# Six of sixteen experts of tile 1 weighted in one VectorE operation and summed by GpSimd

**Profiler page.** The page is one execution under the profiler, slowest core; times in us unless marked ns, Lnnn a source line. Parts: engine busy times, 40 slices in busy tenths (PEclk is TensorE's granted clock), DMA queues, the critical chain, the costliest instruction groups (busy, mean ns, idle before and its releaser), DMA issues.

```text
span 277.4 us, 6496 instructions; the slowest of 8 cores (275.1 to 277.4 us)
## 1 busy us (share of the span) xinstructions
PE 260.2 (94%) x1837; PEld 196.0 (71%) x1837; DVE 211.3 (76%) x555; ACT 197.4 (71%) x470; POOL 149.3 (54%) x123
## 2 busy tenths in 40 slices
PE   7999798999999998989999898999999899999994
PEld 3743474546788766677788676987787597888784
DVE  0627768787878798997989988958875876578895
ACT  2576859999766557577977558987977249886760
POOL 2125115596676625705265237376867408999850
PEclk9999999999999999979999999999999999999999
DMA  6999400000000000000000000021101001900001
GB/s 191 262 343 331 158 0 2 0 1 4 1 2 0 4 1 0 4 0 2 2 1 4 0 2 1 4 77 40 38 22 22 2 0 31 231 9 1 2 38 38
DMA packets 3985, 12.99 MB, mean 47 GB/s; under 512 B 464, under 2 KB 864, under 8 KB 3440
## 3 DMA queue, kind: packets, MB, share of 16 engines
q1 hardware_dynamic: 3952, 12.59, 15.5%
HBM read 12.03 MB, written 0.56 MB: 45 GB/s over the span
## 4 chain that ended last, share of the span: by engine, by line
PE 69%; DVE 15%; issue 7%; ACT 6%; POOL 2%; DVEq 1%; ACTq 0%; POOLq 0%
PE ps L589 9%; PE ps L593 7%; PE ps L590 7%; PE ps L743 7%; PE ps L861 5%; PE ps L846 4%; PE ps L849 4%; PE ps L847 4%; PE ps L646 3%; PE ps L786 3%; ACT ex L936 3%; PE ps L693 3%; DVE x_at L1242 2%; PE ps L797 2%; PE ps L598 2%
## 5 line engine op out<-in xcount | busy, mean ns | idle before, releaser
L1363 POOL TENSOR_TENSOR work<-work 128x512 f32<-128x512 f32 x32 | 40.9, 1283 | 37.8 <-ACT work L982 37.7
L998 ACT ACTIVATE work<-ps 128x512 f32<-128x512 f32 x64 | 38.2, 598 | 9.2 <-PE ps L593 7.7
L1242 DVE SCALAR_TENSOR_TENSOR x_at<-ps,r,x_at 128x128 f32<-128x128 f32 x128 | 35.9, 343 | 4.4 <-PE ps L743 3.5
L743 PEld LDWEIGHTS ps<-w,work 128*128 128x128 f32 x256 | 33.2, 195 | 7.2 <-issue 5.5
L743 PE MATMUL ps<-w,work 128*128 128x128 f32 x256 | 35.6, 284 | 0.9 <-POOL work L1363 0.9
L517 POOL TENSOR_TENSOR s_lo<-work,s_hi 128x512 fp32r<-128x512 f32 x16 | 20.7, 1296 | 17.4 <-ACT s_hi L1003 14.6
L1252 DVE SCALAR_TENSOR_TENSOR work<-work,ps 128x512 f32<-128x512 f32 x32 | 21.4, 683 | 8.7 <-ACT work L998 8.5
L979 ACT ACTIVATE work<-work 128x512 f32<-128x512 f32 x32 | 20.3, 634 | 10.8 <-DVE work L1229 10.7
L1003 ACT ACTIVATE s_hi<-work 128x512 fp32r<-128x512 f32 x33 | 21.0, 637 | 9.0 <-PE ps L849 4.4
L1229 DVE TENSOR_SCALAR work<-ps,packed 128x512 f32<-128x512 f32 x32 | 23.6, 741 | 3.5 <-PE ps L593 3.5
L1260 DVE SCALAR_TENSOR_TENSOR work<-work,ps 128x512 f32<-128x512 f32 x32 | 21.5, 681 | 6.0 <-ACT work L998 4.4
(11 more groups left out here) (210 smaller groups left out, 667.1 us busy)
## 6 DMA issues: line engine op xcount, KB each, us to landing
work<-w SPq DMA_DIRECT2D x1, 2048.0 KB, 16.0
w_sb<-w SPq DMA_DIRECT2D x1, 2048.0 KB, 24.3
kp<-r_rows SPq DMA_DIRECT2D x7, 256.0 KB, 6.6
Cw<-r_rows SPq DMA_DIRECT2D x5, 256.0 KB, 4.5
work<-w10T SPq DMA_DIRECT2D x1, 1024.0 KB, 10.4
w<-w20T SPq DMA_DIRECT2D x1, 1024.0 KB, 18.1
ex<-qk SPq DMA_DIRECT2D x1, 512.0 KB, 4.0
ctx_t<-ctxT SPq DMA_DIRECT2D x2, 256.0 KB, 7.8
```

Of the source, the lines that this page charges most:

```text
L743: mm = pe.matmul(BANK[b][:, P * s:P * s + P], s0[:, j % 3, P * s:P * s + P], w20[:, j, :], start=True, stop=True, skip_group_check=True)
L998: act.activation(s1t[:, j % 6, :] if t else th1[:, j % 2, :], BANK[b], ACT.Tanh, scale=0.5).then_inc(th1_ready[t], 1)
L1242: ins = dve.scalar_tensor_tensor(out=x_at[t][:, s, :], in0=BANK[yb][:, P * s:P * s + P], scalar=r0[t][:, s, j:j + 1], in1=x_at[t][:, s, :] ...
L1363: pool.tensor_tensor(s0[:, j % 3, :], s0[:, j % 3, :], g0[:, j % 3, :], ALU.mult).then_inc(s0_ready[t], 1)
```

**Old kernel.**

| what | before |
|---|---|
| time, median of 3 runs | 279.16 us (279.05 to 280.54) |
| profiled execution, its own time | 278.94 us |
| span of its slowest core | 277.4 us |
| TensorE matmul busy | 260.2 us (94%) |
| VectorE busy | 211.3 us (76%) |
| ScalarE busy | 197.4 us (71%) |
| GpSimd busy | 149.3 us (54%) |
| chain that ended last, TensorE | 69% of the span |
| chain that ended last, VectorE | 15% of the span |

**Computes.**

```python
x = x + _L0_xattn_ref(_layernorm(x, axis=-1), ctx_1024, ...)
x = x + _L0_ffn_ref(_layernorm(x, axis=-1), ...)      # here
...
def _L0_ffn_ref(x, ...):                              # E = 16 experts, K = 4
    t = x * rsqrt(mean(x * x) + EPS) * scale
    ...                                               # route: softmax of the 4 largest of 16
    def step(acc, p):
        w1, b1, w2, b2, r = p
        h = jnp.einsum('bth,ih->bti', t, w1) + b1
        s = _swiglu(h)
        y = jnp.einsum('bti,hi->bth', s, w2) + b2
        return (acc + r[..., None] * y, None)
    ...
    return x + acc
```

**Change tried.** For tile 1, experts 1, 5, 7, 9, 11 and 13 are handled apart. VectorE multiplies the whole result of such an expert, 128 x 512 in PSUM, with the expert's weights, broadcast along the 128 columns of each quarter, into one of two SBUF buffers (the last two slots of `kp`), and frees the bank. GpSimd adds that buffer to the norm `z`, in place, and each buffer is used again once GpSimd has read it. The other ten experts go on as before into `x_at`, which for tile 1 no longer waits for GpSimd's addition of the norm: ahead of expert 14 VectorE adds `z`, with the six experts in it, to `x_at`. Tile 0 is computed as before. All four order tables are new, for the whole program.

```diff
+SHARED = ((), (1, 5, 7, 9, 11, 13))
+SHARED_SUM = E0 - 2
...
-MERGE = ("000000000000000000000101000000001000001000010000000011111101010111011222111111212222111112122222"
...
+MERGE = ("000000000000000000001000000100001000010000000010110110101010010221112112011111211122212221101122"
...
+        weighed = [kp[:, n, :].rearrange("p (s d) -> p s d", s=SUBS) for n in (6, 7)]
...
                 elif name == "acc0":
                     yb = banks_of("y0", j)[0]
-                    if j == 0:
-                        dve.wait_ge(x1z_ready[t], 1)
+                    before = max([i for i in range(j) if i not in SHARED[t]], default=None)
+                    if j in SHARED[t]:
+                        n = SHARED[t].index(j)
+                        wait_full(dve, yb, "y0", j, t)
+                        if n > 1:
+                            dve.wait_ge(summed[t], n - 1)
+                        elif t:
+                            dve.wait_ge(summed[0], len(SHARED[0]))
+                        dve.tensor_tensor(weighed[n % 2], BANK[yb].rearrange("p (s d) -> p s d", s=SUBS),
+                                          r0[t][:, :, j:j + 1].to_broadcast([P, SUBS, D]),
+                                          ALU.mult).then_inc(free[yb], 1)
+                        continue
+                    if j == 0:
+                        if not SHARED[t]:
+                            dve.wait_ge(x1z_ready[t], 1)
                         dve.wait_ge(route_ready[t], 1)
-                    elif j == BIASED:
+                    elif j >= BIASED > before:
                         wait_emptied(dve, banks_of("rb", 0)[0], "rb", 0, t)
                     else:
-                        wait_emptied(dve, banks_of("y0", j - 1)[0], "y0", j - 1, t)
+                        wait_emptied(dve, banks_of("y0", before)[0], "y0", before, t)
+                    if j == SHARED_SUM and SHARED[t]:
+                        dve.wait_ge(summed[t], len(SHARED[t]))
+                        dve.tensor_tensor(x_at[t][:, :, :], x_at[t][:, :, :], z[t][:, :, :],
+                                          ALU.add).then_inc(x1z_ready[t], 1)
+                        dve.wait_ge(x1z_ready[t], 1)
                     wait_full(dve, yb, "y0", j, t)
...
+                elif name == "acc0" and j in SHARED[t]:
+                    n = SHARED[t].index(j)
+                    if n:
+                        pool.wait_ge(summed[t], n)
+                    else:
+                        pool.wait_ge(z2_ready[t], 1)
+                    wait_emptied(pool, banks_of("y0", j)[0], "y0", j, t)
+                    pool.tensor_tensor(z[t][:, :, :], z[t][:, :, :], weighed[n % 2], ALU.add).then_inc(summed[t], 1)
-                elif name == "ln_apply" and j == 2:
+                elif name == "ln_apply" and j == 2 and not SHARED[t]:
```

More of the change, by code:

```diff
@@ L191 @@
            + [of(t, second_experts(t)) for t in range(TILES)] + [of(1, [("w21s", p) for p in range(SUBS)])])
-MERGE = ("000000000000000000000101000000001000001000010000000011111101010111011222111111212222111112122222"
[L195 to L198, removed]
-         "555555555555555555555555555555555555555555555555555555555555555555555555555555555555555555555555"
-         "555555545545555555555555555555555555555555555")
@@ L203 @@
[L203 to L209, removed]
@@ L212 @@
[L212 to L218, removed]
@@ L221 @@
[L221 to L227, removed]
+MERGE = ("000000000000000000001000000100001000010000000010110110101010010221112112011111211122212221101122"
+         "202111222222122222221212222212122222212222212626222226122222211202221021020110331033310333333333"
+         "030333333233363013300300313033330003330330330303003330333303333330130333330330301144044114440144"
+         "314410444444441444014440444414444444111444444444444444444444444444144444441444444414441441144414"
+         "444411444444444444114444444444444444444144444411444414444414414441511145555545555555551554555555"
+         "555555555555555555555555555555555555555555555555555555554555555555555555555555555555555545555555"
+         "555555555555555555555555555555555555555555555")
@@ new lines @@
+MERGE_VECTOR = ("000000000000000000000010000000000101001000000101101010001000101210011121112121111221121122221122"
+         "121222121222212222121221222221222222220122222201222112202222221112222212210313031313133303330333"
+         "033033663303333301303300003303333033330303333030333001010333333336033003334303333430144410144440"
+         "041404414144444414444144144441444444444144444444444444444444141444444444144444444411444444414414"
+         "441414444441444446444541144441444444444444444441444410444444141454111545155445554555555555551555"
+         "555555555555555555555555555555555555555555555555555555555555555555555555555555555555555555555555"
+         "555554555555555555555555555555455555555555555")
@@ new lines @@
+MERGE_SCALAR = ("000000000000000000001000000000001010000000010011011000001011010021111111101222111222121121121222"
+         "122212221122222222212212222212221222221221212121112222212212221100023033010103332333333232330303"
+         "320033333033020333330133003003003033333320330033330333330323303310300434101314413014443433404166"
+         "404414414433444414444044466444414441444444444444414414444444444141444444444144444441414444444441"
+         "441414444414444444444444414444441444414444444414441414441111414555445155455555545551555555555555"
+         "555555555555555555555554555555555555554555545555555555555555555555554555555555554555555555555555"
+         "555555555555555555555555555455555555555555555")
@@ new lines @@
+MERGE_GPSIMD = ("000000000000002000000100000000010010000111000001200010011010002011321111211122211021211110222011"
+         "212221212222212121222221212122222222121222022112402222122123120222422221033233333333334321004143"
+         "333100234344303334130330330130000030400132333334313040333043033301444033343333014343434043343033"
+         "134314463104044441644404446441134444444444444444444444444444114440444114444411041444164411414041"
+         "444414444444441411144044444444454441444445445444445541444544414541555555545455555454555555555555"
+         "555555555555545555555555555555154455555515555155555555555455555555155555455555555555555415555555"
+         "555555555555555555555555555555555555555155555")
@@ L458, in build_program @@
         x1z_ready = sems("x1z_ready")
+        summed = sems("summed")
         route_step = sems("route_step")
```

**Estimate beforehand.** TensorE was taken to bound the whole program, VectorE the start of tile 1's first feed-forward; about a third of 3.7 us, 1.2 us, comes through, the added 0.7 us covered: 279.2 - 1.2 = 278.0 us, between 275.8 and 280.4.

**After the run.** Run time went up by 1.0%.

| what | before | after |
|---|---|---|
| time, median | 279.74 us (279.05 to 280.54, 4 runs) | 282.94 us (281.4 to 284.4, 4 runs) |
| ratio to before, 95% interval | | 1.0104 (1.0057 to 1.0150) |
| profiled execution, its own time | 278.94 us | 282.27 us |
| span of its slowest core | 277.4 us (core 5) | 280.7 us (core 2) |
| TensorE matmul busy | 260.2 us | 260.9 us |

The change made the kernel 1% slower. (The 279.16 us of the page before is the median of three of these four runs.) One run of the kernel before (303.07 us) and one of norm_stt (310.72 us) fell into a slower state, with a mean granted clock of 0.81 to 0.93 on the four cores of one die, and no ratio and no mean span here counts them.

The account below looks back on a forecast made before the run.

Parts of the forecast that it names:

- VectorE's gain, "3.4 us": Tile 1's first feed-forward: 8.2 us of operations leave VectorE, products of 4.1 us and a 0.7 us addition come.
- GpSimd's six sums of 1280 ns: Same stage: GpSimd gets six additions of 1279 ns, loses one, 6.4 us net, fitting its 25.3 us of idle.
- About a third of the 3.7 us, 1.2 us, to come through: From 110 to 130 us, a lighter VectorE could return at most 3.7 us of TensorE idle and clock; 1.2 us expected.
- The 1.5 us of clock: From 120 to 130 us TensorE, busy 9.62 us, runs at clock 0.84, so 1.5 us could be given back.
- The added 0.7 us being covered by VectorE's earlier arrival: At the stage's end the norm's addition puts 0.7 us on the chain, but VectorE arrives earlier by its gain.
- The way named to the other side: Addition and wait for GpSimd's last sum (0.7 + 1.3 us) delay tile 1's next norm, nothing gained: 281.2 us; slower: 0.21.

Follow-up runs that it names:

- norm_stt: The change with tile 1's value products and tile 0's fourth-norm transposes ahead of expert 15's second product, that norm's operations written as scalar_tensor_tensor: 283.31 us, ratio 1.0135.

**Why the prediction was wrong.**

It forecast 278.0 us; the change took 282.94, 1.04% above before. The main cause is the new order tables, not the shared experts: with the new tables and all sixteen experts added as before the change, the kernel took 282.22 us, 1.0112 (1.0072 to 1.0152) times before, as much as the change itself. The prediction's sum has no term for the tables, though the diff replaces all four; that is the step that failed first. The sharing under the old tables was not run, so what it does there stays open.

The loss has two parts. One is there at full clock, counted on one core of each kernel from the start of tile 0's third norm on VectorE (about 102 us) to the end: 173.36 us before, 174.71 with the new tables alone, and 175.24 with the change when products that nobody reads fill TensorE's wait and keep its clock up. So the tables cost 1.35 us and the sharing about 0.5. The other part is a lower clock on most cores, told below.

What the tables do is read from the trace of the run without sharing. Tile 0's residual comes 1.0 us earlier, but tile 1's expert 15 is pushed back: its bias step stands on VectorE 2.8 us later, behind that residual, its second product starts 2.0 us later, and TensorE, in order, stands idle 2.99 us in front of it (3.33 us with the sharing), with tile 1's value products, which need nothing from it, queued behind. With the change and the value products moved ahead of that product the wait fell from 3.33 to 1.46 us, but the end at full clock stayed at 175.13 us. No run put the bias step back in its place, so that this one step of the tables makes the loss is argued and not shown.

Point by point:

- **VectorE's gain, "3.4 us".** The operations and their durations were right (344, 686 and 677 ns), the sum was not: 24 x 343 ns adds up durations that overlap, and four of these operations in a row take 1.13 us. VectorE's busy time for them fell from 17.9 to 16.0 us, by 1.9 us. GpSimd's six sums of 1280 ns were right.
- **"About a third of the 3.7 us, 1.2 us, to come through".** This step failed. TensorE's idle time in the stage's first 10 us did not shrink (busy 7.66 us, 8.23 before). With the tables held fixed, the sharing took VectorE's busy time between 110 and 148 us from 36.4 to 34.6 us and left TensorE's as it was (35.2 and 35.1 us), and tile 0's residual came at the same moment (45.9 us after the start of tile 0's third norm; 46.9 before the change). A busy share of 95% next to an idle TensorE was read as a bound. TensorE's waits from 110 to 120 us were for single steps of VectorE, the additions of the first experts and of the experts' weighted biases, and of the six shared experts only two are weighted before 130 us.
- **The 1.5 us of clock** in that sum was read from one core. Three of the eight cores (1, 4 and 5) had a clock of 0.83 to 0.85 from 120 to 130 us before the change; the other five had 1.00. After the change it fell elsewhere as well: behind the 3.33 us in which TensorE stood, it was 0.66 to 0.83 from 150 to 160 us on all eight cores, and with the tables alone it was lowered there on seven of eight. With products that nobody reads put into that wait of the changed kernel the clock stayed at 1.00, the cores' mean span fell from 279.5 to 277.8 us and the time to 281.77 us. Keeping the clock up thus gave back 1.7 of the 3.1 us that the mean span had lost.
- **"The added 0.7 us being covered by VectorE's earlier arrival".** This failed too. The norm of tile 0 ahead of that addition took 3.05 us instead of 1.12: two of its four operations stood for as long as a GpSimd operation beside them. One of these is expert 15's product, which the tables alone put there (2.06 us without the sharing), the other the sum of expert 13. With that sum left out, on top of a TensorE order that puts the value products and tile 0's transposes first, the norm took 1.11 us, and the end on cores at full clock came 0.8 us earlier (174.40 instead of 175.18 us after the start of the third norm). The last 1.0 us against before is read from the trace of that run and was not taken away by itself: VectorE waits 1.32 us for expert 15's late product.
- **The way named to the other side**, 281.2 us by the addition and the wait for GpSimd's last sum while the stage gives nothing back, had the sign right, and that the stage gave nothing back. That it came within 2 us was luck: with neither the addition nor the sums the kernel lost as much. It lacked the tables, TensorE's wait and the clock after it.

The Trainium skill, "SBUF — State Buffer", section "Who interferes with whom", states that a `tensor_scalar` in a two-port mode, or a VectorE instruction with two SBUF inputs beside a GpSimd one that reads SBUF, shares a pair of ports with GpSimd, and that whichever issues first blocks the other for its whole length. The traces agree: operations of 342 ns took up to 1316 ns beside GpSimd's 1.27 us, a scalar_tensor_tensor with two SBUF inputs up to 1393 ns, and the other way round a GpSimd product took 1.71 us instead of 1.28 beside VectorE's addition. In which mode the `tensor_scalar` ran, no run shows. The prediction priced GpSimd's sums by GpSimd's idle time and by the product they delay, and put what they do to VectorE at nothing.

**What to carry to other kernels.**

Where several engines follow fixed orders, a change of the orders is a change of its own, to be priced and, if it can be, run by itself: look which step each in-order engine has in front of a late one, and whether work that needs nothing is queued behind it. Price short operations by what a row of them takes (four of 344 ns took 1.13 us here), not by their durations added up. An operation moved to an idle engine can be paid for by a neighbour beside which it runs (the norm went from 1.12 to 3.05 us); place it where that neighbour has no step on the chain. On eight cores the slowest counts, so a wait that lets the clock fall on some of them can hide a gain that a core at full clock shows.

**What the hardware showed unexpectedly.**

The clock fell by core, not for the chip: in one execution of the change, from 150 to 160 us, it was 0.66 on core 0 and 0.83 on core 1, which run the same program. With the value products moved ahead, core 2 had 1.00 from 150 to 170 us and ended 277.5 us, and core 0 fell to 0.70 from 160 to 170 us and ended at 278.9, with TensorE busy alike (6.69 and 6.80 us) in the 10 us before. Two GpSimd operations of 128 x 512, 2.5 us together, lengthened four VectorE operations from 1.12 to 3.05 us, though both engines were far from busy there by their shares over the program (76% and 55%).
